# Expert layer computed only for the two chosen experts per token, inside the attention loop

**Profiler page.** One profiled execution on the slowest core, in us unless ns is written; L12 is line 12 of the kernel. 1 busy time (PEld: TensorE's weight loads), 2 busy tenths in 40 slices (PEclk: granted clock), 3 DMA queues, 4 the chain that ended last, 5 costly groups with the idle time before them and its releaser, 6 DMA issues. The chain is left out here.

```text
span 4807.7 us, 79602 instructions
## 1 busy us (share of the span) xinstructions
PE 4577.8 (95%) x22413; PEld 2814.1 (59%) x22413; DVE 3104.4 (65%) x6733; ACT 2178.8 (45%) x3219; POOL 934.9 (19%) x1501
## 2 busy tenths in 40 slices
PE   3279999999999999999999999997999999999999
PEld 2246666666666666666666666664555555555555
DVE  8855555555555555555555555554878787777776
ACT  1044444444444444444444444444555555555554
POOL 0011111111111111111111110000333333333333
PEclk7679999999999999999999999998999999999999
DMA  3000000000000000000000000001000000000000
GB/s 74 8 3 0 0 1 0 0 0 0 0 0 0 0 0 0 0 0 0 0 0 0 0 0 0 0 0 23 6 7 5 7 5 5 7 5 7 5 5 8
DMA packets 60221, 21.94 MB, mean 5 GB/s; under 512 B 51664, under 2 KB 59984, under 8 KB 59984
## 3 DMA queue, kind: packets, MB, share of 16 engines
q1 hardware_dynamic: 59704, 21.47, 2.1%
q10 hardware_dynamic: 480, 0.00, 0.0%
HBM read 12.82 MB, written 8.65 MB: 4 GB/s over the span
## 5 line engine op out<-in xcount | busy, mean ns | idle before, releaser
L635 ACT ACTIVATE probs<-scores 128x768 f32<-128x768 f32 (+1 forms) x1496 | 1166.0, 792 | 1662.6 <-PE scores L753 1615.4
L884 DVE TENSOR_REDUCE maxima<-tops 128x1 f32<-128x512 f32 x2112 | 1368.5, 687 | 484.4 <-PE tops L712 479.8
L764 PE MATMUL turned<-probs,values 128*64 128x384 f32 x5808 | 1139.2, 499 | 0.0
L751 PE MATMUL scores<-query,keys 100*128 (+1 forms) x2904 | 1011.2, 348 | 0.7 <-issue 0.7
L753 PE MATMUL scores<-query,keys 128*128 (+1 forms) x2904 | 986.1, 340 | 0.0
L712 PE MATMUL tops<-keys,next_q 100*128 100x512 f32 (+1 forms) x2376 | 945.0, 416 | 3.1 <-DVE maxima L884 2.4
L1172 ACT ACTIVATE hidden<-ps_hid,b 128x512 f32<-128x512 f32 x1056 | 703.8, 686 | 536.2 <-PE ps_hid L1227 491.9
L1395 DVE TENSOR_TENSOR gated<-hidden,ps_gate 128x512 f32<-128x512 f32 x1056 | 684.5, 684 | 108.8 <-PE ps_gate L1234 82.4
L712 PEld LDWEIGHTS tops<-keys,next_q 100*128 100x128 f32 x2376 | 442.1, 190 | 370.2 <-DVE maxima L884 265.3
L764 PEld LDWEIGHTS turned<-probs,values 128*64 128x64 f32 x5808 | 358.4, 136 | 471.9 <-issue 390.6
L751 PEld LDWEIGHTS scores<-query,keys 100*128 100x128 f32 x2904 | 551.4, 190 | 129.2 <-issue 73.3
(11 more groups left out here) (145 smaller groups left out, 3298.4 us busy)
## 6 DMA issues: line engine op xcount, KB each, us to landing
out<-result SPq DMA_DIRECT2D x66, 128.0 KB, 2.0
tokens<-in_x SPq DMA_DIRECT2D x8, 256.0 KB, 5.0
w_raw<-in_L_ffn_w SPq DMA_DIRECT2D x2, 512.0 KB, 6.0
pick_raw<-in_pick SPq DMA_DIRECT2D x1, 1024.0 KB, 9.6
waves_q<-in_waves_k SPq DMA_DIRECT2D x1, 594.0 KB
waves_q<-in_waves_q SPq DMA_DIRECT2D x1, 594.0 KB
w<-in_L_ffn_w SPq DMA_DIRECT2D x1, 512.0 KB, 7.9
residual<-in_txt SPq DMA_DIRECT2D x8, 32.0 KB, 2.7
```

What stands on the lines that cost most here:

```text
L635: nc.scalar.activation(probs[:, prob_slot(u), 0:k, :], scores[score_slot(u)][:, 0:k, 0:CHUNK], ACT.Exp).then_inc(S["p_done"], 1)
L751: nc.tensor.matmul(scores[score_slot(u)][:, i, 0:CHUNK], keys1[0:E1, cols], query1[0:E1, at], start=True, stop=False)
L764: mm = nc.tensor.matmul(acc[i * CH:(i + 1) * CH, 0:CHUNK], values[:, p, t, :], probs[:, prob_slot(u), i, :], start=(u == 0), stop=(t >= TI ...
L884: ins = nc.vector.tensor_reduce(maxima[:, t, j:j + 1], tops[k % 2][:, :], AX.X, ALU.max)
```

**Old kernel.**

| | before |
|---|---|
| median of 3 runs | 4809.07 us |
| profiled execution | 4809.47 us, span 4807.7 us |
| TensorE busy (matmul), share of the span | 95% |
| VectorE, ScalarE, GpSimd busy | 65%, 45%, 19% |
| DMA traffic over the span | 21.94 MB, mean 5 GB/s |
| first instruction of `experts` in the chain of waits | at 3304.91 us |

**Computes.**

```python
h = _L0_tok_ref(x, ...)                       # batch norm, depthwise 3x3 convolution, linear: (8, 4096, 64)
h = jnp.concatenate([h, txt], axis=1)         # (8, 4224, 64)
h = h + _L0_attn_ref(_layernorm(h, axis=-1), ...)
h = h + _L0_ffn_ref(_layernorm(h, axis=-1), ...)

def _L0_ffn_ref(x, gate_w, gate_b, w1, b1, w2, b2, gamma, beta):
    B, S, H, F, E, K = (8, 1024, 64, 128, 16, 2)
    gate_logits = x @ gate_w + gate_b
    topk_vals, topk_idx = jax.lax.top_k(gate_logits, K)
    topk_w = jax.nn.softmax(topk_vals, axis=-1)
    h = jax.nn.relu(jnp.einsum('bsh,ehf->bsef', x, w1) + b1)
    expert_out = jnp.einsum('bsef,efh->bseh', h, w2) + b2
    sel = jnp.take_along_axis(expert_out, topk_idx[:, :, :, None], axis=2)
    moe = jnp.sum(topk_w[..., None] * sel, axis=2)
    y = x + moe
    mu = jnp.mean(y, axis=-1, keepdims=True)
    var = jnp.var(y, axis=-1, keepdims=True)
    return (y - mu) / jnp.sqrt(var + EPS) * gamma + beta
```

**Change tried.** The block `experts` goes. A step of `attend` now also routes the 384 tokens of the step before: it normalises them, finds the two best experts, ranks the tokens within each expert by matmuls with a triangular matrix, and writes both copies of each token row to a DRAM table that is sorted by expert, with six indirect DMAs on GpSimd. From the second batch on, nine of the eleven steps of a batch run three "trios" each for the batch before: a trio loads three sorted tiles of 128 rows and the packed weights of their experts (196 KB a tile), transposes the tiles, runs both layers and stores the outputs to DRAM. From the third batch on a step also picks the output rows of 384 tokens of two batches ago with six indirect DMAs, weights them, normalises and stores. After the last step come the 27 trios of the last batch and the output of the last two batches. `tokenise` also fills the two row tables in DRAM (80 MB and 40 MB) with zeros and makes the weight pack in DRAM. The bias waves of the queries are now loaded by chunk.

```diff
+TRIO = 3
+TRIOS = 27
+STEP_TRIOS = 3
+REGION = TILES
+PARITY = EXPERTS * REGION + TRIOS * TRIO
+PACK = 2 * HIDDEN + 2 * CH
+Z_COLS = CH + 4
...
+            pack = scratch.pack
+            sp.dma_start(pack[0:EXPERTS, :, 2 * HIDDEN:2 * HIDDEN + CH], d["L0_ffn_w2"]).then_inc(pack_in, 16)
+            sp.dma_start(pack[0:EXPERTS, :, 2 * HIDDEN + CH:],
+                         d["L0_ffn_b2"].unsqueeze(1).broadcast_to([EXPERTS, P, CH])).then_inc(pack_in, 16)
+            for w in range(W_PARTS):
+                these = slice(w * PART_EXPERTS, (w + 1) * PART_EXPERTS)
+                if w:
+                    sp.wait_ge(w1_split, 2 * w)
+                for half in range(2):
+                    sp.dma_start(w1_raw[half * CH:(half + 1) * CH],
+                                 d["L0_ffn_w1"][these].rearrange("e c f -> c e f")).then_inc(w1_in, 16)
+                sp.dma_start(w1_last[:], d["L0_ffn_w1"][these, CH - 1, :].partition_broadcast(P)).then_inc(w1_in, 16)
+                sp.wait_ge(w1_folded, w + 1)
+                sp.dma_start(w1_fold[CH - 1:CH], d["L0_ffn_b1"][these].unsqueeze(0)).then_inc(b1_in, 16)
+                sp.wait_ge(w1_split, 2 * w + 2)
+                for k, part in enumerate((w1_high, w1_low)):
+                    sp.dma_start(pack[these, :, k * HIDDEN:(k + 1) * HIDDEN].rearrange("e p f -> p e f"),
+                                 part[:].bitcast(F32)).then_inc(w1_kept, 16)
+            sp.wait_ge(w1_kept, 32 * W_PARTS)
+            sp.wait_ge(pack_in, 48)
+            sp.wait_ge(zero_in, 48)
...
+            act.wait_ge(zero_set, 1)
+            for part in range(2):
+                rows = scratch.rows[part * PARITY * P:(part + 1) * PARITY * P].rearrange("(p r) c -> p (r c)", p=P)
+                act.dma_start(rows.rearrange("p (n k) -> p n k", k=ZERO),
+                              zero[:].unsqueeze(1).broadcast_to([P, PARITY * P // ZERO, ZERO])).then_inc(zero_in, 16)
+            act.dma_start(scratch.outputs.rearrange("(p r) c -> p (r c)", p=P).rearrange("p (n k) -> p n k", k=ZERO),
+                          zero[:].unsqueeze(1).broadcast_to([P, PARITY * P // ZERO, ZERO])).then_inc(zero_in, 16)
+            act.dma_start(scratch.pack[EXPERTS], zero[:, 0:PACK]).then_inc(pack_in, 16)
...
+class Scratch:
+    def __init__(self, nc):
+        self.rows = nc.dram_tensor("token_rows", (2 * PARITY * P, 2 * CH), F32, kind="Internal").ap()
+        self.outputs = nc.dram_tensor("expert_rows", (2 * PARITY * P, CH), F32, kind="Internal").ap()
+        self.pack = nc.dram_tensor("expert_pack", (EXPERTS + 1, P, PACK), F32, kind="Internal").ap()
+        self.kept = nc.dram_tensor("kept_tokens", (STEPS, P, CHUNK_TILES * Z_COLS), F32, kind="Internal").ap()
...
+            def batch(b, p):
+                n0 = b * CHUNKS
+                known = b if isinstance(b, int) else 2
+                prep = known < BATCH - 1
+                for c in range(2):
+                    step(Step(b, p, c, n0 + c, (p, c + 1), prep, route=known + c > 0, scatter=known > 0,
+                              table=known > 0 and c == 1, ffn=False, ffn_next=known > 0 and c == 1, back=known > 1))
+                with eng.Fori(2, CHUNKS - 1) as c:
+                    step(Step(b, p, c, n0 + c, (p, c + 1), prep, route=True, scatter=True,
+                              table=False, ffn=known > 0, ffn_next=known > 0, back=known > 1))
+                c = CHUNKS - 1
+                step(Step(b, p, c, n0 + c, (1 - p, 0) if prep else None, prep, route=True, scatter=True,
+                          table=False, ffn=known > 0, ffn_next=False, back=known > 1))
...
+            def load_trio(f, at):
+                sp.wait_ge(S["turn_mm"], f + 1)
+                stand_alone(sp, S["sp_passed"])
+                for j in range(TRIO):
+                    tile = entry(at, j, 0)
+                    sp.dma_start(z_slot[:, j, :], tiles_in[ds(tile, 1)].rearrange("t p c -> p (t c)")).then_inc(S["z_in"], 16)
+                sp.wait_ge(S["y_added"], f + 1)
+                stand_alone(sp, S["sp_passed"])
+                for j in range(TRIO):
+                    expert = entry(at, j, 1)
+                    sp.dma_start(w_slot[:, j, :].bitcast(F32),
+                                 scratch.pack[ds(expert, 1)].rearrange("t p c -> p (t c)")).then_inc(S["w_in"], 16)
+            def keep_trio(f, at):
+                sp.wait_ge(S["y_added"], f + 2)
+                stand_alone(sp, S["sp_passed"])
+                for j in range(TRIO):
+                    tile = entry(at, j, 0)
+                    sp.dma_start(tiles_out[ds(tile, 1)].rearrange("t p c -> p (t c)"), y_slot[:, j, :]).then_inc(S["y_kept"], 16)
+            def load_back(m):
+                sp.wait_ge(S["y_dve"], m * Y_OPS + 1)
+                stand_alone(sp, S["sp_passed"])
+                sp.dma_start(z_back[:].rearrange("p t c -> p (t c)"),
+                             scratch.kept[ds(m, 1)].rearrange("m p c -> p (m c)")).then_inc(S["back_in"], 16)
+            def store(m):
+                sp.wait_ge(S["result_ready"], m + 1)
+                stand_alone(sp, S["sp_passed"])
+                sp.dma_start(flat[ds(m * CHUNK_TILES, CHUNK_TILES)].rearrange("t p c -> p t c"), result[:]).then_inc(S["stored"], 16)
...
+            def trios(i, last):
+                load_back((BATCH - 2) * CHUNKS + i)
+                for k in range(STEP_TRIOS):
+                    at = i * STEP_TRIOS + k
+                    if not last or k < STEP_TRIOS - 1:
+                        load_trio((BATCH - 1) * TRIOS + at + 1, at + 1)
+                    keep_trio((BATCH - 1) * TRIOS + at, at)
+                store((BATCH - 2) * CHUNKS + i)
...
+            def scatter(r):
+                pool.wait_ge(S["r_dve"], r * R_OPS + R_ROWS)
+                stand_alone(pool, S["pool_passed"])
+                for t in range(CHUNK_TILES):
+                    for k in range(2):
+                        at = z[:, t, CH + 2 + k:CH + 3 + k].bitcast(U32)
+                        nc.gpsimd.indirect_dma_start(scratch.rows, bass.IndirectOffsetOnAxis(ap=at, axis=0),
+                                                     z_rows[:, t, :], None).then_inc(S["scattered"], 16)
+            def pick(m, b):
+                pool.wait_ge(S["back_in"], 16 * m + 16)
+                pool.wait_ge(S["y_dve"], m * Y_OPS + 1)
+                pool.wait_ge(S["y_kept"], (b + 1) * TRIOS * TRIO_LOADS + TRIO_LOADS)
+                stand_alone(pool, S["pool_passed"])
+                for t in range(CHUNK_TILES):
+                    for k in range(2):
+                        at = z_back[:, t, CH + 2 + k:CH + 3 + k].bitcast(U32)
+                        nc.gpsimd.indirect_dma_start(picked[:, t, k, :], None, scratch.outputs,
+                                                     bass.IndirectOffsetOnAxis(ap=at, axis=0)).then_inc(S["picked_in"], 16)
...
+                if a.back:
+                    pick(a.read_back, a.b - 2)
+                if a.prep:
...
+                if a.scatter:
+                    if a.back and isinstance(a.c, int) and a.c == 1:
+                        pool.wait_ge(S["turn_mm"], (a.b - 1) * TRIOS + 1)
+                    scatter(n - 2)
+                if a.back:
+                    output_stats(a.read_back)
+                if a.route:
+                    token_low(n - 1)
+                if a.back:
+                    output_norm(a.read_back)
...
+            def back(m, b):
+                pick(m, b)
+                output_stats(m)
+                output_norm(m)
...
+            def round_tiles(f):
+                act.wait_ge(S["turn_mm"], f + 2)
+                nc.scalar.activation(halves[:], misc[:, 0:TRIO * P], ACT.Identity).then_inc(S["turn_used"], 1)
+            def relu(f):
+                act.wait_ge(S["hid_mm"], f + 1)
+                act.wait_ge(S["y_mm"], f + 1)
+                nc.scalar.activation(hidden[:], misc[:, 0:TRIO * P], ACT.Relu).then_inc(S["hid_done"], 1)
...
+            def gate_logits(r):
+                pe.wait_ge(S["z_copied"], r + 1)
+                for t in range(CHUNK_TILES):
+                    mm = nc.tensor.matmul(misc[:, t * EXPERTS:(t + 1) * EXPERTS], z_t[:, t * P:(t + 1) * P], gate_w[:],
+                                          start=True, stop=True)
+                mm.then_inc(S["log_ready"], 1)
+            def ranks(r):
+                pe.wait_ge(S["r_dve"], r * R_OPS + R_MARKS)
+                to = tops[0][:, 0:(CHUNK_TILES + 1) * EXPERTS]
+                for t in range(CHUNK_TILES + 1):
+                    moved = marks[:, CHUNK_TILES - t:2 * CHUNK_TILES + 1 - t].rearrange("p t e -> p (t e)")
+                    mm = nc.tensor.matmul(to, (all_ones if t else before)[:], moved, start=(t == 0), stop=(t == CHUNK_TILES))
+                mm.then_inc(S["rank_mm"], 1)
...
+            def turn_tiles(f):
+                pe.wait_ge(S["z_in"], (f + 1) * TRIO_LOADS)
+                stand_alone(pe, S["pe_passed"])
```

(195 more changed lines are left out.)

927 lines of the change are left out of this document (444 added, 483 removed).

**Forecast.** The prediction took TensorE to bound attention and experts. It summed 410 us of first stage, 3700 us of attention steps and 560 us of serial tail to 4670 us, range 4430 to 5000.

**Effect.** Change in run time: +4.2%.

| | before | after |
|---|---|---|
| median | 4808.94 us (4 runs) | 5013.27 us (4 runs, 4983.06 to 5027.57) |
| ratio | | 1.0416, 95% interval 1.038 to 1.0453 |
| profiled execution, span | 4809.47 us, 4807.7 us | 4983.06 us, 4981.2 us |
| TensorE, VectorE, ScalarE, GpSimd busy | 95%, 65%, 45%, 19% | 74%, 52%, 33%, 43% |
| DMA traffic | 21.94 MB | 411.96 MB |

The change made the kernel slower by 4.2%.

The account below looks back on a forecast made before the run.

Parts of the forecast that it names:

- the start: First stage, token loads and convolution: the zero fill makes it some 120 us longer than its 290, so 410 us.
- the attention steps: Attention loop: 44 us for each of 63 steps with trios, 37 us for 25 others; 3700 us instead of 3010.
- serial tail: After the last step: 27 trios at about 10 us, 13 output chunks at about 18, some 50 us besides; 560 us.
- the price of the 120 MB of zeros: DRAM table fill in the first stage: taken as 350 us, making that stage some 120 us longer.
- The rate of the fill: Zero fill of 120 MB: 527 us at 227 GB/s, taken as 350 us because its packets are longer than 256 bytes.
- small matmuls: TensorE in attention steps: 0.13 us each; about 58, 7.5 us, with three trios, about 13, 1.7 us, when only routing.
- waiting for weights: Steps with trios: packed weights need about 6 us, some 4 are covered, so TensorE waits about 2.5 us a step.
- The named way to be slower: GpSimd in attention: indirect DMAs cost 2.5 us each, steps stretch to 50 us and more, about 5150 us; slower overall 0.30.

**Why the prediction was wrong.**

The forecast was 4670 us, faster; the kernel took 5013 us, slower. **The main cause: the change takes 1508 us of experts off the path and puts 1682 us on it, 308 at the start, 747 in the attention steps and 627 in a serial tail. The forecast had 1370 for the three, and the term that was mis-sized is the start: 120 us forecast, 308 measured.** That error of 188 us is the largest part of the 304 us between the forecast difference and that of the profiled execution.

- **The step that failed is the price of the 120 MB of zeros: 350 us of fill, beside a first stage of 290 us, were to make that stage "some 120 us longer"; it became 308 us longer.** The forecast treated the zeros as bytes that overlap the stage. (How 350 beside 290 makes 120 and not 60 it does not say.) In the trace they don't overlap with it: ScalarE is inside the four DMA issues from 9.2 to 305.3 us, and the first activation, on which the convolution waits, begins at 307.7 instead of 11.6 us. The stage then runs nearly as long as before, only 296 us later; the other 12 us are not taken apart by a run. Each issue but the first stays on the engine for most of the time of the DMA ahead of it: the first takes 0.65 us, the next three 96, 92 and 107 us, and each ends 17 to 25 us before the DMA ahead has landed. What exactly releases an issue, no run shows. The last of them issues only 192 KB, and it alone costs a third of the hold.
- **Shown by taking the parts apart.** The three large fills alone, put into the kernel before, cost 185 us: there nothing is queued behind the third, and ScalarE goes on at 195 us. The 192 KB moved to the sync engine's queue brought 137 us back in the changed kernel (4876.65 us), and ScalarE went on at 196 instead of 305 us; tables with 61% of the bytes brought 130 us (4883.50 us), with ScalarE going on at 188 us.
- **Freeing ScalarE is not enough.** With the same bytes spread so that no engine was held, the kernel took 4870.47 us. TensorE then waited 206 us for tokens whose loads shared the DMA engines with the fills. So both hold in part: the position in the queue sets who waits, and 313 us of fill are hard to hide in a stage of 235 us that loads its own data. With the fills on GpSimd's queue (4876.52 us) TensorE waited 80.7 us for tokens, and the weight pack, in which GpSimd has a part, ended the stage at 400 us, 80 us behind the last token outputs. No run took the whole 308 us away. In the variants with all the bytes the start still cost 166 us (fills on GpSimd), 179 (spread over three queues) and 191 (only the 192 KB moved), so 120 was too low even where fill and stage did overlap; a kernel without the fill was not run, since rows that are never written hold no numbers.
- **The rate of the fill was nearly right.** The forecast had 350 us; the three large fills took 313 us from the first issue to the last landing. The Trainium skill ("DMA: Bandwidth & Descriptors", "Measured (HBM→SBUF, 128 partitions, SWDGE, issued from GpSimd)") gives 425 GB/s for one load of 16 MB, by which the fill would take 282 us, an estimate; the traces, with these stores and the token loads together, show 400 to 418 GB/s in most slices.
- **The steps came close, in part by luck.** The forecast was 44 us for a step with three trios and 37 for the others, from a step of 34.2 us, 7.5 us of small matmuls and 2.5 us of waiting for weights. The sums that end two such steps stand 44.48 us apart:

```profile
2082.38 0.49 ACT L1060 ACTIVATE summed<-turned 128x384 f32<-128x384 f32 x1 [0.27 <-PE turned L1239]
2126.86 0.49 ACT L1060 ACTIVATE summed<-turned 128x384 f32<-128x384 f32 x1 [0.27 <-PE turned L1239]
```

  With 63 of the 87 intervals at 44.48, the others have (3712.8 - 63 x 44.48) / 24 = 37.9 us. A small matmul took 0.13 us of TensorE before and 47.6/324 = 0.15 us for the output layer. The busy time of the engines in this step (length, then busy us and instructions of TensorE, its weight loads, VectorE, ScalarE and GpSimd, then granted clock, DMA share, GB/s):

```profile
2082.38:2126.86 44.48, 40.48 (x235) 28.54 (x236) 27.02 (x73) 18.76 (x31) 24.30 (x34) 1.00 0.30 81
```

  TensorE is busy 40.48 us, 6.3 more than the 34.2 of a whole step before. It waits 1.6 us for weights, and 2.4 us before the transposes until VectorE has emptied their PSUM bank, a wait that the forecast did not have. So the matmuls and the wait for weights were put too high (with the weight loads left out the steps got 2.0 us shorter each), and the term that was missing made up for it. Over all steps the change cost 747 us, 57 more than forecast.
- **The tail was right in kind, and its forecast of 560 us was 67 us short.** A trio took (4694.4 - 4397.2) / 26 = 11.4 us by the first and the last bias addition, not 10, and an output chunk 20.9, not 18. What sets a trio there is the sync engine's queue, where three loads of rows, three of weights and three stores follow each other:

```profile
4430.05 2.74 SPq L741 DMA_DIRECT2D z_slot<-token_rows  x3
4433.83 2.67 SPq L746 DMA_DIRECT2D w_slot<-expert_pack  x3
4437.43 2.74 SPq L754 DMA_DIRECT2D expert_rows<-y_slot  x3
4441.22 2.73 SPq L741 DMA_DIRECT2D z_slot<-token_rows  x3
```

  One round is 11.2 us. By the chain of waits from 4390 to 4700 us, over nine tenths of the time is the sync engine's instructions and time in which it waited for nothing that the profile shows; 36% alone is the line that reads the number of a tile or an expert into a register before each DMA, and 30% the issues themselves. Without the three weight loads a trio took (4507.8 - 4266.3) / 26 = 9.3 us. An output chunk is a chain through one set of buffers, from load to six indirect DMAs, sums, norm and store; two results in a row:

```profile
4870.03 0.59 POOL L973 TENSOR_TENSOR result<-y_cent,residual 128x192 f32<-128x192 f32 x1 [0.29 <-POOL y_cent L969]
...
4890.97 0.59 POOL L973 TENSOR_TENSOR result<-y_cent,residual 128x192 f32<-128x192 f32 x1 [0.29 <-POOL y_cent L969]
```

- **The named way to be slower did not happen.** It was an indirect DMA at 2.5 us on GpSimd. Measured are 0.95 to 1.04 us each, and GpSimd is busy 549 of 1000 us in attention.

What stays open: what releases a held issue, how much of the start is left once the hold, the contention and the late weight pack are gone, and why the executions of the changed kernel differ by 45 us among themselves, where those of before differ by 1.2.

**What to carry to other kernels.**

Price a large DMA twice: by its bytes, and by what its issuing engine has to do next, above all if another DMA follows on the same queue; on ScalarE's queue even 192 KB behind a large fill held the engine 107 us. Put bulk fills on a queue whose engine has nothing else to do, with nothing behind them. Starting them after the loads that the first stage needs is the next thing to try; no run here did. When work is moved out of a serial stage into another, add up what stays serial at both ends: here the prologue and the tail together gave back 935 of 1508 us, while the part that was folded into the busy loop cost close to what was counted.

**What the runs showed of the hardware that was not expected.**

- An issue on ScalarE's queue of 40 MB behind another held the engine 96 us; one of 80 MB with nothing large before it held it 0.65 us; one of 192 KB behind 40 MB held it 107 us. In the changed kernel each hold ended 17 to 25 us before the DMA ahead had landed. On GpSimd's queue the second and third large fill began 116 us late, each when the one ahead had landed, and 192 KB behind the third went out in 0.64 us.
- Stores of zeros in pieces of 4.9 KB, with the token loads between them, ran at 400 to 418 GB/s in most slices, against a peak of 227 GB/s in the kernel before, whose loads of tokens have pieces of 256 bytes.
- An indirect DMA of 128 rows cost GpSimd 0.95 us, and a dynamic DMA on the sync engine about 1.2 us of queue time (nine in 11.2 us), of which the issue itself is 0.35 us.
